# Six transformer layers on one core: V projected once a token, the output projection moved to the body's opening, VectorE's and ScalarE's order rewritten

## The chip, the core and the metric

One core of a Trainium2 chip runs the whole program in one launch. The metric is device time in microseconds, the median of several runs. A profiled execution is one further run with the hardware profiler on. TensorE does matrix products and transposes (as products with an identity), VectorE (DVE), ScalarE (ACT) and GpSimd (POOL) do the rest, SyncE (SP) issues DMAs. Each engine runs its own list of instructions in order and waits on semaphores.

## What is computed

The input x has 8 sequences of 256 tokens of 128 values. First x = x + norm(attention(norm(x))), a global attention of 16 heads, not touched here. Then, on the normed result, six layers:

```
for i in range(6):
    x = attn_layer(shift_tokens(x)) + x      # qkv = x @ Wqkv (128 -> 3*1024); q, k l2-normed, scaled, rotated
    x = ffn_layer(shift_tokens(x)) + x       # layernorm, x @ W1 (gated by gelu), @ W2
```

The attention of a layer is local: 16 heads of 64, blocks of 32 tokens, each block of queries sees its own and the preceding block of keys and values, softmax with a mask, then @ Wo. shift_tokens delays half the channels by one token. At the end a last norm is added to x.

## The kernel before, in words

`build_layers` holds the six layers. Its unit of work is a sequence in a layer; there are 48. Each engine walks a loop of **bodies** (`walk`): body n does, for four sequences at once, stage F of sequence n (project Q and K, rotate, sum squares; and V), stage A of a = n-1 (transpose Q and K, scores, softmax, P·V), stage C of t = n-2 (transpose O, project out, add, mean, deviation, variance) and stage E of r = n-3 (the FFN). Bodies 3 to 47 have all four; the bodies 0 to 2 and 48 to 50 are partial. A layer begins every 8 bodies; there VectorE splits the new QKV weights into a high and a low part (`split`), for products in three passes (`raw`, L1176 to L1178; `values`, L1192 to L1194).

The order inside a body is written out by hand in `step` of each engine:

- **TensorE** opens with `spread_root` (L1276; it waits for the diagonals of the roots, `dg`), then transposes of Q/K (L1203) and of O (L1250), scores, eight raw units, the hidden units of the FFN (L1288), probabilities' transposes (L1221), P·V (L1234), the projection (`project_out`, L1258, all 16 matmuls between two groups of P·V), means, variances, and closes with `values`: eight V units.
- **V** is computed for four overlapping windows of 128 tokens (`NU` = 4), in two halves of the heads, so each token is projected twice: `V[:, u]` holds two pairs of blocks, as P·V reads them. The results go through the two banks of `wide`.
- **VectorE** ends a body with `rotate` (L1006) and `sum_squares` (L1010) of the last raw units and `roots` (L1019 to L102, one chain of 14 or so small instructions with a wait behind each). The next body begins with `diagonals` (L1057) and `norm_x` (L1063, L1064), which `hidden` needs. `center` (L1031, L1032) takes a group's scores to the exponential, `take_o` (L1040, L1041) reads P·V.
- **ScalarE** copies Q/K (L858), O (L882), P (L875) and V (L865) out of PSUM, squares (L849), and does `probs` (exponential, L870) and `gelu` (L895). These two need different tables: a table load (ACT_TABLE_LOAD) stands ahead of the first of one kind after the other. The order of the two kinds in a full body is probs 0, gelu 0, gelu 1, gelu 2, probs 1, probs 2, probs 3.
- **GpSimd** applies the roots to Q and K (`apply_norms`, L819), half of them, then makes the next input's high and low part (`prepare`, L796 to L799), then the other half, then `add_turned` (L810, L811).
- **SP** loads weights: the next layer's QKV weights once VectorE has split the last, Wo, and the FFN's.

The V units of a body and the waits that tie them (L1180):

```
half, u = j // NU, j % NU
if j < 2:
    need(pe, o_read, n * NG)
else:
    pe.wait_ge(v_copied, n * NV + j - 1)
k0 = WIN * BLOCKS[2 * u]
```

Of the kernel before, what the change touches and what calls it, by code (L numbers as in the profile page):

```python
# [18 lines left out]
ALU = mybir.AluOpType  # L19
# [3 lines left out]
P = 128  # L23
# [28 lines left out]
NV = 2 * NU  # L52
NO = 4
# [587 lines left out]
def build_layers(nc, x1, X, idf, idb, stage, w_loaded, w_qkv, qk_scale, w_o, ffn_par, w_1, w_2, rot, w_mask, out):  # L641
# [6 lines left out]
    with ctx:  # L648
# [55 lines left out]
        v_ready, v_copied = sem("v_ready"), sem("v_copied")  # L704
# [12 lines left out]
        CONSTS, FFN_PARTS, WPARTS = 3, 3, 3  # L717
# [37 lines left out]
        def _(sp):  # L755
# [20 lines left out]
        def _(pool):  # L776
# [3 lines left out]
            nc.gpsimd.memset(V[:, :, :, HD:VW], 1.0)  # L780
# [9 lines left out]
            def prepare(n, b):  # L790
# [4 lines left out]
                need_apart(pool, scaled, (n - 1) * NUN + NUN // 2)  # L795
# [45 lines left out]
        def _(act):  # L841
# [18 lines left out]
            def copy_values(n, j):  # L860
# [3 lines left out]
                half, u = j // NU, j % NU  # L864
                nc.scalar.activation(V[:, u, 8 * half:8 * half + 8, 0:HD], wide[:, j % 2, :].rearrange("p (h d) -> p h d", d=HD),  # L865
# [11 lines left out]
            def copy_oT(t, k):  # L877
# [3 lines left out]
                i, c = k // 2, 4 * (k % 2)  # L881
                nc.scalar.activation(OT[:, c:c + 4, P * i:P * i + P], tb[:, (k + 1) % 2, :].rearrange("p (c q) -> p c q", c=4),  # L882
# [7 lines left out]
            def gelu(r, j):  # L890
# [4 lines left out]
                nc.scalar.activation(gl[:, j % 2, :], tb[:, (j + 1) % 2, 0:T], ACT.Gelu, bias=fpar[:, 3 + FC + j:4 + FC + j]).then_inc(gelu_ready, 1)  # L895

            def step(n, b, F, A, C, E):
                a, t, r = n - 1, n - 2, n - 3
                if A:
                    copy_qk(a, 0)  # L900
                    copy_qk(a, 1)
                if C:
                    copy_oT(t, 0)
# [3 lines left out]
                if C:  # L907
                    copy_oT(t, 1)
                    copy_oT(t, 2)
                if F:  # L910
                    square(n, 0)
                if A:
                    copy_qk(a, 4)
                if C:
                    copy_oT(t, 3)
                if A:
                    probs(a, 0)
                if F:
                    square(n, 1)
                if A:  # L920
                    copy_qk(a, 5)
                if E:
                    gelu(r, 0)
                if A:
                    copy_qk(a, 6)
                if E:
                    gelu(r, 1)
                if A:
                    copy_qk(a, 7)
                if F:  # L930
                    square(n, 2)
                if A:
                    copy_pT(a, 0)
# [14 lines left out]
                if F:  # L948
                    square(n, 5)
# [18 lines left out]
        def _(dve):  # L968
            step_v, step_t = Steps(dve, v_step), Steps(dve, t_step)
            V_BODY = 1 + RSQRT_STEPS - 1  # L970
# [14 lines left out]
            def top(l):  # L985
# [513 lines left out]
```

## Time and profile before

| | us |
|---|---|
| median of 3 runs | 2532.76 (2532.32 to 2534.62) |
| the profiled execution: time of the run | 2526.78 |
| its span, first to last instruction | 2524.8 |
| TensorE busy | 2108.4 (84%) |
| VectorE busy | 1880.5 (74%) |
| ScalarE busy | 1362.1 (54%) |
| GpSimd busy | 1081.0 (43%) |

The layers take about 2130 us of the span; the part ahead of them is not touched. An average over the span mixes the parts, so the body is read by itself, in a timeline. A timeline row has the start in us from the span's begin, the duration (of all merged instructions), the engine, the line, the operation, output and input, the count, and in brackets the idle time of the engine before it with what ended it. Matmuls overlap: a row of one lasts beyond the start of the next, so their pace is read from start to start.

### The profile page before, as it was taken

The numbers are of one execution on the slowest core, as the hardware profiler recorded it, in microseconds if no ns is written. First come the engines' busy times: TensorE is split into PE (matmuls) and PEld (weight loads), VectorE is DVE, ScalarE is ACT, GpSimd is POOL, SyncE is SP. The second block draws the span as 40 slices with busy tenths as digits, with TensorE's granted clock in tenths as the row PEclk, the third lists the DMA queues.
The fourth block names the chain that finished last, engine by engine and source line by source line (L and its number), as shares of the span: only waits on it lengthen the run. The fifth ranks groups of instructions, "written<-read, shape, count | busy, mean of one in ns | idle before, by whom it ended". The sixth has DMA issues, their size and how long they took to land.

```text
span 2524.8 us, 85106 instructions
## 1 busy us (share of the span) xinstructions
PE 2108.4 (84%) x33737; PEld 1639.0 (65%) x33929; DVE 1880.5 (74%) x3469; ACT 1362.1 (54%) x2449; POOL 1081.0 (43%) x1385
## 2 busy tenths in 40 slices
PE   5988617889789898789898898987898987989894
PEld 3555405767677777667676777776676766767673
DVE  6898857777777777777777777777777776777764
ACT  3677614555465656455554556564565654555551
POOL 3000006454544545454555445454454545454530
PEclk7687959999999999999999999998999998999997
DMA  1000110000001000000000010000010000000000
GB/s 56 12 27 27 36 38 27 3 0 0 0 2 43 0 0 0 0 8 34 0 0 0 0 43 0 0 0 0 8 34 0 0 0 0 18 0 0 0 1 17
DMA packets 14798, 27.47 MB, mean 11 GB/s; under 512 B 4835, under 2 KB 10382, under 8 KB 13966
## 3 DMA queue, kind: packets, MB, share of 16 engines
q1 hardware_dynamic: 12670, 25.56, 2.9%
q10 hardware_dynamic: 2064, 1.05, 0.1%
q8 instruction: 41, 0.67, 0.1%
q14 instruction: 23, 0.19, 0.0%
HBM read 21.22 MB, written 5.37 MB: 11 GB/s over the span
## 4 chain that ended last, share of the span: by engine, by line
PE 50%; DVE 16%; issue 12%; ACT 5%; POOL 1%; DVEq 1%; DMA 0%; ACTq 0%; SPq 0%; POOLq 0%
PE scb L1214 8%; PE tb L1258 7%; PE wide L1234 6%; DVE nrm L1010 5%; PE wide L1203 4%; PE rawb L1176 4%; PE scb L1221 3%; PE rawb L1178 3%; PE rawb L1177 3%; PE tb L1288 3%; PE tb L1294 2%; PE tb L1289 2%; DVE dg L1057 2%; PE tb L1250 2%; ACT kT L858 2%
## 5 line engine op out<-in xcount | busy, mean ns | idle before, releaser
L810 POOL TENSOR_TENSOR part<-cs 128x256 f32<-128x256 f32 x384 | 279.0, 727 | 836.9 <-DVE cs L1006 834.6
L1006 DVE TENSOR_TENSOR cs<-rawb,rots 128x1024 f32<-128x1024 f32 x384 | 469.7, 1223 | 103.4 <-ACT sq L849 92.8
L849 ACT ACTIVATE sq<-rawb 128x512 f32<-128x512 f32 x384 | 229.2, 597 | 451.9 <-PE rawb L1178 446.9
L819 POOL TENSOR_TENSOR part<-part,nrm 128x512 f32<-128x512 f32 x384 | 397.2, 1066 | 156.3 <-DVE nrm L102 149.3
L865 ACT ACTIVATE V<-wide 128x512 f32<-128x512 f32 x384 | 230.1, 599 | 122.1 <-PE wide L1194 105.7
L1031 DVE TENSOR_REDUCE mx<-scb 128x8 f32<-128x512 f32 x192 | 132.3, 689 | 206.2 <-PE scb L1214 206.2
L811 POOL TENSOR_TENSOR part<-cs 128x256 f32<-128x256 f32 x384 | 280.1, 729 | 0.0
L1214 PE MATMUL scb<-kT,qT 64*32 64x64 f32 x12288 | 211.9, 218 | 65.1 <-ACT kT L858 33.0
L1234 PEld LDWEIGHTS wide<-V,pT 64*32 64x32 f32 x12288 | 185.3, 107 | 89.8 <-issue 89.8
L1234 PE MATMUL wide<-V,pT 64*32 64x65 f32 x12288 | 215.3, 219 | 24.6 <-issue 24.3
L1010 DVE TENSOR_REDUCE nrm<-sq 128x16 f32<-128x1024 f32 x192 | 232.1, 1209 | 0.0
L1203 PE MATMUL wide<-idf,part 128*128 128x128 f32 x1536 | 228.1, 282 | 2.3 <-POOL part L819 2.1
L1214 PEld LDWEIGHTS scb<-kT,qT 64*32 64x32 f32 x12288 | 180.7, 107 | 53.6 <-issue 53.6
L1203 PEld LDWEIGHTS wide<-idf,part 128*128 128x128 f32 x1536 | 181.8, 144 | 37.3 <-POOL part L819 12.6
L1176 PE MATMUL rawb<-wh,xh 128*128 128x512 f32 x384 | 185.7, 484 | 17.8 <-POOL xl L799 12.3
L858 ACT ACTIVATE qT<-wide 128x512 f32<-128x512 f32 x192 | 111.1, 601 | 130.0 <-PE wide L1203 129.9
L1192 PE MATMUL wide<-wh,xh 128*128 128x512 f32 x384 | 171.1, 446 | 3.5 <-DVE O L1041 1.2
L1258 PE MATMUL tb<-OT,wo 128*128 128x256 f32 x768 | 173.7, 379 | 0.0
L882 ACT ACTIVATE OT<-tb 128x512 f32<-128x512 f32 x192 | 117.3, 611 | 87.0 <-PE tb L1250 86.9
L1258 PEld LDWEIGHTS tb<-OT,wo 128*128 128x128 f32 x768 | 142.3, 190 | 17.4
L1178 PE MATMUL rawb<-wh,xl 128*128 128x512 f32 x384 | 152.8, 398 | 0.0
L1194 PE MATMUL wide<-wh,xl 128*128 128x512 f32 x384 | 152.6, 397 | 0.0
(205 smaller groups left out, 4248.7 us busy)
## 6 DMA issues: line engine op xcount, KB each, us to landing
stage<-w_qkv_dram SPq DMA_DIRECT2D x6, 1536.0 KB, 6.7
scratch<-g_osb SPq DMA_DIRECT2D x8, 512.0 KB, 2.6
wo<-w_o_dram SPq DMA_DIRECT2D x6, 512.0 KB, 3.4
w<-w_dram SPq DMA_DIRECT2D x6, 384.0 KB, 3.0
w<-w_dram SPq DMA_DIRECT2D x6, 192.0 KB, 2.8
g_oc<-scratch SPq DMA_DIRECT2D x32, 32.0 KB
g_oden<-inverses SPq DMA_DIRECT2D x32, 32.0 KB
out_dram<-x ACTq DMA_DIRECT2D x1, 1024.0 KB, 5.1
```

The source lines that it names most:

```text
L810: nc.gpsimd.tensor_tensor(dst[:, :, 0, :], c[:, :, 0, :], s[:, :, 1, :], ALU.add)
L811: nc.gpsimd.tensor_tensor(dst[:, :, 1, :], c[:, :, 1, :], s[:, :, 0, :], ALU.add).then_inc(added, 1)
L819: nc.gpsimd.tensor_tensor(p3, p3, nrm[:, 2, UH * u:UH * u + UH].unsqueeze(2).to_broadcast([P, UH, HD]), ALU.mult).then_inc(scaled, 1)
L849: nc.scalar.activation(sq[:, u % RING, :], rawb[:, u % 2, :], ACT.Square).then_inc(squared, 1)
L865: nc.scalar.activation(V[:, u, 8 * half:8 * half + 8, 0:HD], wide[:, j % 2, :].rearrange("p (h d) -> p h d", d=HD), ACT.Copy).then_inc(v_c ...
L1006: nc.vector.tensor_tensor(dst, src, tab, ALU.mult).then_inc(turned, 1)
L1010: nc.vector.tensor_reduce(nrm[:, 0, UH * u:UH * u + 2 * UH], sq[:, u % RING:u % RING + 2, :].rearrange("p k (h d) -> p (k h) d", d=HD), AX ...
L1176: mm(ps, x_hi, wh[:, cols], start=True, stop=False)
L1203: last = nc.tensor.transpose(wide[:, u % 2, P * c:P * c + P], part[:, u, P * c:P * c + P], idf[:])
L1214: last = mm(scb[m0:m0 + WIN, g % 2, KW * at:KW * at + KW], qT[r0:r0 + HD, c, WIN * u:WIN * u + WIN], kT[r0:r0 + HD, c, WIN * u:WIN * u + K ...
L1234: last = mm(wide[q0:q0 + WIN, u // 4, VW * h:VW * h + VW], pT[k0:k0 + KW, g % 2, at // 2, WIN * h:WIN * h + WIN], V[k0:k0 + KW, at // 2, G ...
L1258: last = mm(tb[:, 1, 0:T], wo[:, c, :], OT[:, c, :], start=c == 0, stop=c == QC - 1)
```

## The change

- V is computed once a token: two windows of 128 tokens (`TT` = 2) in two halves, four units in place of eight (`NV` = 4), through the banks of the scores (`scb`) instead of `wide`. ScalarE copies them to `V[:, 1]` and `V[:, 3]`. The two shifted windows, `V[:, 0]` and `V[:, 2]`, are made from these by three DMAs inside SBUF (`move_values`, on SP), which the first P·V waits for (`v_moved`).
- Units 0 and 1 stay at the end of body n; units 2 and 3 stand in body n+1 between the transposes of O, which now open the body (and use `wide`). GpSimd's `prepare` therefore comes after them, ahead of all of `apply_norms`.
- The projection is cut in two halves, before and after the first raw unit; `spread_root` comes after it.
- The splits of a layer's weights move from ahead of the body into it.
- The orders of ScalarE, VectorE and TensorE are rewritten.

```diff
-NV = 2 * NU
+NV = 2 * TT
...
+def layer(l, more):
+    move_values(l * B)
+    if more:
+        sp.wait_ge(w_low, sp.to_reg(WPARTS * (l + 1)))
+        sp.dma_start(stage[:], w_qkv[l + 1]).then_inc(w_loaded, 16)
+    sp.wait_ge(y_ready, sp.to_reg(B * l))
+    sp.dma_start(wo[:], w_o[l]).then_inc(wo_in, 16)
+    move_values(l * B + 1)
+    sp.wait_ge(x_updated, sp.to_reg(B + l * B))
+    load_ffn(l)
+    with sp.Fori(2, B) as b:
+        move_values(l * B + b)
+
+def move_values(n):
+
+    sp.wait_ge(v_copied, sp.to_reg((n + 1) * NV))
+    for dst, src in ((V[WIN:P, 0, :, :], V[0:P - WIN, 1, :, :]), (V[0:WIN, 2, :, :], V[P - WIN:P, 1, :, :]),
+                     (V[WIN:P, 2, :, :], V[0:P - WIN, 3, :, :])):
+        sp.dma_start(dst, src).then_inc(v_moved, 16)
+
 sp.dma_start(wo[:], w_o[0]).then_inc(wo_in, 16)
 load_ffn(0)
-with sp.Fori(1, DEPTH) as l:
-    sp.wait_ge(w_low, sp.to_reg(WPARTS * l))
-    sp.dma_start(stage[:], w_qkv[l]).then_inc(w_loaded, 16)
-    sp.wait_ge(y_ready, sp.to_reg(B * l))
-    sp.dma_start(wo[:], w_o[l]).then_inc(wo_in, 16)
-    sp.wait_ge(x_updated, sp.to_reg(B + l * B))
-    load_ffn(l)
+sp.wait_ge(cleared, 1)
+move_values(0)
+sp.wait_ge(w_low, WPARTS)
+sp.dma_start(stage[:], w_qkv[1]).then_inc(w_loaded, 16)
+with sp.Fori(1, B) as b:
+    move_values(b)
+with sp.Fori(1, DEPTH - 1) as l:
+    layer(l, True)
+layer(DEPTH - 1, False)
...
-    need_apart(pool, scaled, (n - 1) * NUN + NUN // 2)
+    need_apart(pool, added, n * NUN)
...
-    if u == NUN // 2 and F:
+    if u == 0 and F:
...
-    if A:
-        for u in range(NUN // 2):
-            apply_norms(n - 1, u, F)
     if F:
         prepare(n, b)
     if A:
-        for u in range(NUN // 2, NUN):
+        for u in range(NUN):
             apply_norms(n - 1, u, F)
...
 def values(n, l, j):
-    half, u = j // NU, j % NU
+    half, i = j // TT, j % TT
     if j == 0:
         pe.wait_ge(w_low, WPARTS * l + 3)
-    if j < 2:
-        need(pe, o_read, n * NG)
-    else:
+    if j >= 2:
         pe.wait_ge(v_copied, n * NV + j - 1)
-
-    k0 = WIN * BLOCKS[2 * u]
-    x_hi, x_lo = xh[:, k0:k0 + P], xl[:, k0:k0 + P]
-    ps, cols = wide[:, j % 2, :], slice(2 * INNER + UW * half, 2 * INNER + UW * half + UW)
+    x_hi, x_lo = xh[:, WIN + P * i:WIN + P * i + P], xl[:, WIN + P * i:WIN + P * i + P]
+    ps, cols = scb[:, j % 2, :], slice(2 * INNER + UW * half, 2 * INNER + UW * half + UW)
     mm(ps, x_hi, wh[:, cols], start=True, stop=False)
     mm(ps, x_hi, wl[:, cols], start=False, stop=False)
     mm(ps, x_lo, wh[:, cols], start=False, stop=True).then_inc(v_ready, 1)

-def transpose_qk(a, u):
+def transpose_qk(a, u, C):
     pe.wait_ge(scaled, a * NUN + u + 1)
     if u < 2:
-        pe.wait_ge(v_copied, a * NV + NV - 1 + u)
+        if C:
+            pe.wait_ge(ot_copied, (a - 1) * NO + 3 + u)
     else:
         pe.wait_ge(tq_copied, a * NUN + u - 1)
...
-    need(pe, pt_copied, a * NG + g - 1)
+    if g < 2:
+        pe.wait_ge(v_copied, a * NV + 3 + g)
+    else:
+        pe.wait_ge(pt_copied, a * NG + g - 1)
...
-        pe.wait_ge(v_copied, (a + 1) * NV)
         pe.wait_ge(tq_copied, (a + 1) * NUN)
+        wait_apart(pe, cleared, v_moved, 16 * VMOVES * (a + 1))
...
-def transpose_o(t, k, E):
+def transpose_o(t, k):
     if k == 0:
         pe.wait_ge(o_read, (t + 1) * NG)
-        pe.wait_ge(root_ready, t + 2)
-    elif k == 1:
-        need(pe, dev_ready, t)
-        if E:
-            pe.wait_ge(xn_ready, t)
-    else:
+    elif k >= 2:
         pe.wait_ge(ot_copied, t * NO + k - 1)
-    i, c0 = k // 2, 4 * (k % 2)
+    i, c0 = k % 2, 4 * (k // 2)
     for c in range(c0, c0 + 4):
-        last = nc.tensor.transpose(tb[:, (k + 1) % 2, P * (c - c0):P * (c - c0) + P],
+        last = nc.tensor.transpose(wide[:, k % 2, P * (c - c0):P * (c - c0) + P],
                                    O[:, i, 2 * c:2 * c + 2, :].rearrange("p h d -> p (h d)"), idf[:])
     last.then_inc(ot_ready, 1)

-def project_out(t):
-    pe.wait_ge(wo_in, 16 * layers_begun(t + 1))
-    pe.wait_ge(ot_copied, (t + 1) * NO)
-    for c in range(QC):
+def project_out(t, half):
+    if half == 0:
+        pe.wait_ge(wo_in, 16 * layers_begun(t + 1))
+        need(pe, dev_ready, t)
+    pe.wait_ge(ot_copied, t * NO + 2 * half + 2)
+    for c in range(4 * half, 4 * half + 4):
         last = mm(tb[:, 1, 0:T], wo[:, c, :], OT[:, c, :], start=c == 0, stop=c == QC - 1)
-    last.then_inc(y_ready, 1)
+    if half == 1:
+        last.then_inc(y_ready, 1)

...
-    if j < 2:
+    if j == 1:
         if C:
-            pe.wait_ge(ot_copied, (r + 1) * NO + 3 + j)
-    else:
+            pe.wait_ge(xf_ready, r + 2)
+    elif j == 2:
         pe.wait_ge(hid_ready, UP + r * FC + 1)
```

The new orders of a full body, one call after the other (n of F, a of A, t of C, r of E, as in the code; VectorE's splits stand only in a body that begins a layer):

```
TensorE: transpose_o 0; values(a) 2; transpose_o 1; values(a) 3; transpose_o 2, 3; project_out half 0; raw 0;
  project_out half 1; spread_root; raw 1; transpose_qk 0, 1; hidden 0; transpose_qk 2, 3; hidden 1; raw 2; scores 0;
  transpose_qk 4, 5; hidden 2; scores 1; raw 3; transpose_qk 6, 7; means; transpose_probs 0; ffn_out; weigh_values 0;
  raw 4; scores 2; transpose_probs 1; weigh_values 1; scores 3; raw 5; transpose_probs 2; variances; weigh_values 2;
  raw 6; transpose_probs 3; weigh_values 3; raw 7; values(n) 0, 1
ScalarE: copy_oT 0; copy_values(a) 2; copy_oT 1; copy_values(a) 3; copy_oT 2, 3; square 0, 1; copy_qk 0, 1; gelu 0;
  copy_qk 2, 3; gelu 1; square 2; copy_qk 4, 5; probs 0; gelu 2; copy_qk 6, 7; probs 1; square 3; copy_pT 0; square_dev;
  square 4; copy_pT 1; probs 2; square 5; copy_pT 2; probs 3; square 6; copy_pT 3; square 7; copy_values(n) 0, 1
VectorE: diagonals; split 0; scale_rotation; rotate 0; norm_x; rotate 1; add_attention; sum_squares 0; split 1, 2;
  gate 0, 1; rotate 2; center 0; gate 2; center 1; rotate 3; sum_squares 2; deviate; take_o 0; add_ffn; rotate 4;
  center 2; take_o 1; center 3; rotate 5; sum_squares 4; take_o 2; rotate 6; take_o 3; rotate 7; sum_squares 6; roots
```

## Rows read from the trace of the kernel before

**Rows 1.** The page's part 2, granted TensorE clock in 40 slices of the span, tenths.
```profile
PEclk7687959999999999999999999998999998999997
```
**Rows 2.** Busy time by stretch: us, PE, PEld, DVE, ACT, POOL, granted clock, DMA.
```profile
1041.20:1087.40 46.20, 39.59 (x668) 31.76 (x672) 34.77 (x57) 24.21 (x42) 19.15 (x26) 0.96 0.00 0
...
1129.74:1172.07 42.33, 38.17 (x668) 30.33 (x672) 31.80 (x53) 24.09 (x42) 21.47 (x29) 1.00 0.15 51
```
**Rows 3.** Timeline of TensorE, one full body and the next one's start.
```profile
1136.23 0.60 PE L1203 MATMUL wide<-idf,part 128*128 128x128 f32 x4
1136.67 0.60 PE L1250 MATMUL tb<-idf,O 128*128 128x128 f32 x4
...
1153.04 3.62 PE L1258 MATMUL tb<-OT,wo 128*128 128x256 f32 x16
1156.59 1.11 PE L1234 MATMUL wide<-V,pT 64*32 64x65 f32 x64
...
1164.05 0.48 PE L1192 MATMUL wide<-wh,xh 128*128 128x512 f32 x1
...
1170.32 0.40 PE L1194 MATMUL wide<-wh,xl 128*128 128x512 f32 x1
1172.07 0.71 PE L1276 MATMUL tb<-dg,ones 128*128 128x128 f32 x4 [1.36 <-DVE dg L1057]
```
**Rows 4.** Timeline of VectorE, the same body.
```profile
1141.48 0.68 DVE L1031 TENSOR_REDUCE mx<-scb 128x8 f32<-128x512 f32 x1
...
1161.54 1.22 DVE L1006 TENSOR_TENSOR cs<-rawb,rots 128x1024 f32<-128x1024 f32 x1
...
1165.19 1.21 DVE L1010 TENSOR_REDUCE nrm<-sq 128x16 f32<-128x1024 f32 x1
...
1169.49 0.23 DVE L102 SCALAR_TENSOR_TENSOR nrm<-nrm 128x66 f32<-128x66 f32 x1
1170.28 1.74 DVE L1057 TENSOR_SCALAR dg<-idf,nrm 128x128 f32<-128x128 f32 x2 [0.56 <-DVE nrm L102]
```
**Rows 5.** Timeline of ScalarE, the same body.
```profile
1136.51 0.60 ACT L849 ACTIVATE sq<-rawb 128x512 f32<-128x512 f32 x1 [0.18 <-PE rawb L1178]
...
1138.96 0.62 ACT L858 ACTIVATE qT<-wide 128x512 f32<-128x512 f32 x1
1139.60 1.28 ACT L895 ACT_TABLE_LOAD   x1
1140.89 0.48 ACT L895 ACTIVATE gl<-tb,fpar 128x256 f32<-128x256 f32 x1
```
**Rows 6.** Timeline of ScalarE, the program's first table load and one in the tail.
```profile
0.75 1.28 ACT L320 ACT_TABLE_LOAD   x1 [0.75 <-PEq L1492]
11.97 1.91 ACT L320 ACTIVATE g_pr<-g_th 128x2048 f32<-128x2048 f32 x1 [9.94 <-DVE g_th L115]
...
2472.47 1.28 ACT L895 ACT_TABLE_LOAD   x1 [0.45 <-PE tb L1289]
```
**Rows 7.** Timeline of GpSimd, the first body again: `prepare` and what follows it.
```profile
1131.88 0.39 POOL L796 CAST xh<-X 64x256 fp32r x1 [0.27 <-POOL part L819]
...
1134.35 4.05 POOL L819 TENSOR_TENSOR part<-part,nrm 128x512 f32<-128x512 f32 x4
```
**Rows 8.** Timeline of TensorE, body 1: transposes of P, then P·V.
```profile
410.40 0.60 PE L1221 MATMUL scb<-idf,pr 128*128 128x128 f32 x4
411.79 1.11 PE L1234 MATMUL wide<-V,pT 64*32 64x65 f32 x64 [0.78 <-issue]
```
**Rows 9.** Timeline of TensorE, behind long waits: a layer's begin, the tail.
```profile
1058.67 0.70 PE L1288 MATMUL tb<-xn,w 128*128 128x256 f32 x2 [1.98 <-DVE hid L1068]
...
2489.08 1.22 PE L1276 MATMUL tb<-dg,ones 128*128 128x128 f32 x4 [3.02 <-DVE dg L1057]
...
2494.11 1.06 PE L1289 MATMUL tb<-xn,w 128*128 128x256 f32 x2
```
**Rows 10.** The page's part 6, a DMA issue: KB each, us to landing.
```profile
wo<-w_o_dram SPq DMA_DIRECT2D x6, 512.0 KB, 3.4
```

More of the change, by code:

```diff
@@ L894, in gelu @@
                 act.wait_ge(hid_ready, UP + r * FC + max(j - 1, 0))
-                nc.scalar.activation(gl[:, j % 2, :], tb[:, (j + 1) % 2, 0:T], ACT.Gelu, bias=fpar[:, 3 + FC + j:4 + FC + j]).then_inc(gelu_ready, 1)
+                nc.scalar.activation(gl[:, j % 2, :], tb[:, j % 2, 0:T], ACT.Gelu, bias=fpar[:, 3 + FC + j:4 + FC + j]).then_inc(gelu_ready, 1)
             def step(n, b, F, A, C, E):
                 a, t, r = n - 1, n - 2, n - 3
+                if C:
+                    copy_oT(t, 0)
+                if A:
+                    copy_values(a, 2)
+                if C:
+                    copy_oT(t, 1)
+                if A:
+                    copy_values(a, 3)
+                if C:
+                    copy_oT(t, 2)
+                    copy_oT(t, 3)
+                if F:
+                    square(n, 0)
+                    square(n, 1)
                 if A:
@@ L932, in step @@
                 if A:
[L933 removed]
+                    copy_qk(a, 4)
+                    copy_qk(a, 5)
+                    probs(a, 0)
                 if E:
@@ L940, in step @@
                 if A:
+                    copy_pT(a, 0)
+                if C:
+                    square_dev(t)
+                if F:
+                    square(n, 4)
+                if A:
                     copy_pT(a, 1)
@@ L943, in step @@
                 if F:
-                    square(n, 4)
+                    square(n, 5)
                 if A:
@@ L952, in step @@
                     copy_pT(a, 3)
-                if C:
-                    square_dev(t)
                 if F:
                     square(n, 7)
-                    for j in range(NV):
-                        copy_values(n, j)
+                    copy_values(n, 0)
+                    copy_values(n, 1)
             walk(act, top, step)
@@ L993, in top, with diagonals @@
                 last.then_inc(rot_ready, 1)
-                split(l, 1)
                 dve.wait_ge(wmask_ready, 1)
                 wait_apart(dve, cleared, rot_ready, l + 1)
+            def diagonals(r):
+                for i in range(TT):
+                    last = nc.vector.tensor_scalar(dg[:, i, :], idf[:], nrm[:, 2, NORMS + i:NORMS + i + 1], None, ALU.mult)
+                last.then_inc(dg_ready, 1)
             def rotate(n, u):
@@ L1052, in deviate @@
                 dve.wait_ge(mean_ready, t + 1)
-                nc.vector.tensor_tensor(dev[:], xf[:], tb[:, 0, 0:T], ALU.subtract).then_inc(dev_ready, 1)
-            def diagonals(r):
-                for i in range(TT):
-                    last = nc.vector.tensor_scalar(dg[:, i, :], idf[:], nrm[:, 2, NORMS + i:NORMS + i + 1], None, ALU.mult)
-                last.then_inc(dg_ready, 1)
+                nc.vector.tensor_tensor(dev[:], xf[:], tb[:, 1, 0:T], ALU.subtract).then_inc(dev_ready, 1)
             def norm_x(r):
@@ L1108, in step @@
                     sum_squares(n, 2)
+                if C:
+                    deviate(t)
+                if A:
+                    take_o(a, 0)
                 if E:
                     add_ffn(r, br)
+                if F:
+                    rotate(n, 4)
                 if A:
+                    center(a, 2)
                     take_o(a, 1)
@@ L1337, in step @@
                 if A:
-                    transpose_probs(a, 0)
+                    scores(a, 0)
+                    transpose_qk(a, 4, C)
+                    transpose_qk(a, 5, C)
                 if E:
@@ L1341, in step @@
                 if A:
-                    weigh_values(a, 0)
-                    scores(a, 2)
+                    scores(a, 1)
                 if F:
@@ L1350, in step @@
                 if A:
+                    weigh_values(a, 0)
+                if F:
+                    raw(n, l, 4)
+                if A:
+                    scores(a, 2)
+                    transpose_probs(a, 1)
                     weigh_values(a, 1)
@@ L1353, in step @@
                 if F:
-                    raw(n, l, 4)
+                    raw(n, l, 5)
                 if A:
@@ L1361, in step @@
                 if F:
-                    raw(n, l, 5)
                     raw(n, l, 6)
@@ L1371, in step @@
                     raw(n, l, 7)
-                if C:
-                    variances(t)
-                if F:
-                    for j in range(NV):
-                        values(n, l, j)
+                    values(n, l, 0)
+                    values(n, l, 1)
             pe.wait_ge(wmask_ready, 1)
```

158 lines of the change are left out of this document (69 added, 89 removed).

## The prediction, made before the changed kernel ran

> **What bounds the kernel now.** I began with the clock line of the page: apart from the opening attention part and the five places where a layer begins, the granted clock is 9 or more tenths [rows 1], so the layers run at the upper level, 2.4 GHz. Then the list of starts of L1276, TensorE's first instruction in a full body: it comes every 42.33 us. There are 45 full bodies (n = 3 to 47), 1905 us of the 2524.8 us span, so a change is worth what it saves in one body times 45. The table by stretches for one of them says TensorE 38.17 us busy, VectorE 31.80, ScalarE 24.09, GpSimd 21.47 at clock 1.00 [rows 2]: TensorE is nearest to its end but idles some 4 us. The timeline of TensorE shows where: the body opens with 1.36 us of waiting for the diagonals, and the eight V units that close it take 6.5 us, 24 matmuls from first to last [rows 3]. VectorE's timeline shows the other half of that seam: the last rotation, the last sum of squares (L1010), the root chain to L102, and the diagonals, which start 0.56 us after it and take 1.74 for two [rows 4]. So two things share the body's end: V work on TensorE, and a serial root chain that it only partly covers.
>
> **The change part by part.** I count t from the loop's turn on TensorE in a full body. Paces are start to start: a group of four transposes 0.44 (L1203 to L1250), a V or raw unit 0.74, the projection 3.55 for sixteen, so 1.75 a half, a group of P·V 1.1 as recorded, 1.05 as a pace [rows 3]; ScalarE starts 0.18 after the modelled end of a matmul, about 0.27 after its pace ends, and a 512-wide ACTIVATE takes 0.60 [rows 5].
>
> *V once a token.* Four units instead of eight: half of 6.5 us, 3.25 us less TensorE work. The four ScalarE copies that go (0.60 each) were beside it. In their place come three DMAs a body on SP's queue, some 0.93 MB. No row shows a transfer inside SBUF; the nearest is 512 KB in 3.4 us [rows 10], so between 3.4 and three of these one after the other, 10; I take 6, the same rate for 0.93 MB. They start when the fourth V copy is done (t = 3.5) and are wanted by the first P·V (t = 25), so I take nothing. On SP they stand ahead of the next layer's weight loads and the loads ahead of them; each of these waits for something older in the body, so nothing is late by it.
>
> *The opening.* Two V units stay at the end, so the last raw unit ends 1.5 us before t = 0. From there: its square 0.97 with the handoffs, rotation 1.13 to 1.15, sum of squares and roots 4.53 (from the start of L1010 at 1165.19 to the end of the last L102 at 1169.72) [rows 4]: roots at 5.15, diagonals at 5.15 + 0.56 + 1.74 = 7.45. TensorE meanwhile has four groups of O transposes, two V units and half the projection: 1.76 + 1.48 + 1.75 = 5.0. Its loop turn is hidden in the trace; it lies between 0 and the 1.36 of waiting, and I take 0.4, from VectorE's 0.56 at the same seam less a usual handoff. So TensorE is at the first raw unit at 5.4. GpSimd may prepare that input only after the last V unit has read the old one (t = 2.76 + 0.27); it takes 2.4 from the first cast to the next work [rows 7]: 5.45. Raw to 6.2, the other half to 7.95, the spread of the roots to 8.5: the diagonals are there, and the 1.36 us wait is gone. Second raw unit 9.25, two groups of Q/K transposes 10.13. VectorE rotates first (to 8.45), then the norm (1.3): 10.1. So the hidden unit runs 10.13 to 11.0.
>
> *The middle.* Here ScalarE's new order decides. Before, the exponential of group 0 came ahead of all three Gelus and the others behind them: two table loads a body. Now it is Gelu, Gelu, exponential, Gelu, exponential: four. A load takes 1.28, and the ACTIVATE after it starts 1.29 after the load [rows 5]. Does a load wait for the data of its ACTIVATE? The first one of the program ran at 0.75, its ACTIVATE at 11.97 after 9.94 us of waiting; one in the tail, where the Gelu has three waits, came only after TensorE [rows 6]. The exponential has a single wait, as the first had, so I let it load early; the other case is the upper bound. Then: copies of Q/K to 11.1, load to 12.4, Gelu 0 to 12.9, two copies, Gelu 1 (hidden unit 1 waits for the added attention at 12.5) 14.3, square 2 15.0. VectorE: rotation 2 from 15.07, the centring of group 0 (0.7 + 0.7 [rows 4]) from 16.2 to 17.6. ScalarE has loaded by 18.55; exponential 19.2, load 20.5, Gelu 2 21.0; VectorE's gate 21.5 and, behind it in its queue, centring 1 22.9; ScalarE's load is done at 23.3, exponential 1 23.9, square 3 24.4, copy of P of group 0 24.9. P·V 0 starts at 25.0. TensorE had all the rest done at 23.0: a new wait of 2.0 us. What is queued behind it is the next raw unit and scores 2; behind VectorE's wait for Gelu 2 (17.6 to 21.1) stand centring 1 and rotation 3.
>
> *The second half.* VectorE then has no gap: rotation 3 at 24.5, sum, deviation, O of group 0, the FFN sum, rotation 4, centring 2, O 1, centring 3, rotation 5, sum, O 2: 12.3 us, to 36.85. TensorE follows with a bare transposes-to-P·V step three times; in the second body, where nothing lies between, that is 1.39 from start to start, 0.95 of it waiting [rows 8]. Copy of P of group 3 at 37.3, P·V 3 to 38.45, last raw unit 39.2, two V units 40.7.
>
> *The sum.* 40.7 against 42.33: of the 3.25 + 1.36 us that go some 3 are given back (2.0 ahead of P·V 0, about 1 in smaller waits), and 1.63 a body stays. Times 45: 73 us. At a layer's begin the same splits stand at other places on VectorE (one ahead of the first rotation, two after the first sum, all exposed in part); that body took 46.20 [rows 2] and I let its surplus stand, within 2 us each. First and last bodies: earlier projection helps the tail, the added loads and the later Q/K transposes cost as much; taken as nothing, 5 us to either side. The profiled execution took 2526.78 us, 1.98 more than its span; the median of the runs is 2532.76, 5.98 above it. 2526.8 - 73 = 2453.4 for such an execution, **2459** for the median.
>
> Bounds in a body: loop turn 0 or 1.36 instead of 0.4 (40.4 to 41.6); loads that wait, 42.25; handoffs 0.05 shorter on some ten steps of the chain, 40.2.
>
> **Table switches by rule and by row.** The trace shows the next ACTIVATE 0.01 us after the load's end and the load 0.02 after the ACTIVATE before it [rows 5]. The Trainium skill, "ScalarE: Activation LUTs", section "What ACT_TABLE_LOAD costs", counts a drain of about 1380 ns besides the 1283 ns load, and under "Table sets: the hidden batching unit" advises doing all calls of one set before those of another, which speaks against this order. By its 2.66 us a switch the two added ones would cost some 2.7 us a body more than by the rows and the sum would be about 2580, an estimate from that page; the rows show the load alone, and I keep to them.
>
> **The rivals.**
> *Loads wait for their data.* Then exponential 0 ends at 19.75 and exponential 1 at 25.5, and P·V 0 starts at 26.5: body 42.25, 4 us saved in all, 2529 (2520 to 2538). For it: the tail's load [rows 6]. Against: it had other waits before it. 0.12.
> *The clock falls.* Place: the 2.0 us wait ahead of P·V 0, in every body. After 3.02 us of idling the spread took 1.22 instead of 0.71 [rows 3, 9], the lower level (1.2 GHz), and a pair was still at 1.06 some 5 us later. Half speed over 4 to 6 us of work that TensorE has lined up there costs 2 to 3 us: body 42.7 to 43.7, 2550 to 2595, slower. Against: after 1.98 us of waiting in a body that begins a layer, the matmuls went on at full speed, 0.70 for a pair with its start-up [rows 9]. It decides if the wait comes out longer than that 1.98, after which the rows still show full speed. 0.11.
> *A switch drains the engine.* As a mechanism here: ScalarE stands still for another load's length, 1.3, at each of the two added switches on the chain exponential 0, Gelu 2, exponential 1: body 43.3, about 2577. Rows show no such gap. 0.03. This is the case of the page named above.
> *The V moves are late.* They would have to take over 21 us; each us more costs 45. Slower. 0.02.
> *The waits are shorter than I count.* TensorE's own work is 34.8 us a body now (38.17 less 3.3); if half of the 5.9 us of waiting that I find goes, 38 us: 2335 to 2420. 0.09.
>
> **How the numbers follow.** Forecast 0.63, at 40.2 to 41.6 a body, layer begins and ends included 2425 to 2505. With rivals at 0.12, 0.11, 0.03, 0.02 and 0.09 the sum is 1. The range 2405 to 2560 takes in nearly all of the forecast (0.62), the waiting loads (0.12) and the near ends of the clock (0.04) and of the short waits (0.02), 0.80; the drain, the late moves and the far ends stay outside. About 0.2% (5 us) is what a measurement of this kernel can tell from no change. Faster by more: 0.63 less 0.01, 0.09 and 0.06 of the waiting loads, 0.77; within: 0.06; slower: 0.11 + 0.03 + 0.02 and a rest of 0.01, 0.17.
>
> **What would show it.** Right: starts of the first O transposes 40.7 apart; no wait of TensorE for the diagonals; 12 V matmuls a body; about 92 more table loads of 1.28; a wait of about 2 us ahead of P·V 0, ended by ScalarE's copy of P; VectorE idle some 3.5 us ahead of the gate of Gelu 2. Wrong: a load of the exponential that starts after the centring; pairs of matmuls at 1.06 behind P·V 0; P·V 0 released by a DMA; a body under 39 or over 42.

## The result, and the profile after

The changed kernel takes 2571.65 us (median of 4 runs, 2569.24 to 2576.07) beside 2533.69 us (2532.32 to 2536.52) for the kernel before on the same chip: ratio 1.0150, interval 1.0133 to 1.0168. It is slower by 38 us; 2459 was forecast, and the upper end of the range was 2560. The profiled execution of after took 2576.07 us with a span of 2574.3, 49.5 more than the span before; it is more than the 38 since this execution was the longest of its four and the profiled one of before, 2526.78, shorter than its median.

The starts of TensorE's spread of the roots (L1301 now) tell where. Regular bodies (the full ones, without the two at the begin of each of five layers), 42.33 us apart before, come in two kinds: 11 of 34 take 42.2 to 42.4 us and 23 take 43.7 to 43.9. The account, in us against before: the 34 regular bodies 33 more; the five pairs of bodies at a layer's begin 18 (496.2 in all, 477.9 before); the way to the first full body 6 (spread at 481.54, 475.18 before); the tail 8 less (88.8 for the last three, 96.6 before). That makes 49 of the 49.5.

Two parts of the page of after: the granted clock in 40 slices, which answers to [rows 1], and the moves of V, three a body; then SP's issue of the three in one body.

```profile
PEclk8877658999899999999999899999999998999997
...
V<-V SPq DMA_DIRECT2D x96, 390.0 KB, 3.7
...
V<-V SPq DMA_DIRECT2D x48, 130.0 KB, 3.5
...
1194.89 2.01 SPq L784 DMA_DIRECT2D V<-V  x3
```

A move lands 3.5 to 3.7 us after its issue. The three are issued one after the other within 2.0 us, so all are in some 5.7 us after the first issue (6 was taken), by 1200.6, and this body's P·V 0 starts at 1218.37. TensorE in a slower body of after, from the opening to P·V 0 and behind it (timeline; t = 0 is the start of the first transposes, 1148.05):

```profile
1148.05 0.60 PE L1270 MATMUL wide<-idf,O 128*128 128x128 f32 x4
...
1153.71 0.47 PE L1201 MATMUL rawb<-wh,xh 128*128 128x512 f32 x1 [0.62 <-POOL xl L824]
...
1156.61 0.71 PE L1301 MATMUL tb<-dg,ones 128*128 128x128 f32 x4 [0.24 <-DVE dg L1018]
...
1158.77 0.67 PE L1313 MATMUL tb<-xn,w 128*128 128x256 f32 x2
...
1161.83 0.70 PE L1313 MATMUL tb<-xn,w 128*128 128x256 f32 x2 [1.08 <-DVE xf L1071]
...
1174.56 1.11 PE L1259 MATMUL wide<-V,pT 64*32 64x65 f32 x64 [2.06 <-issue]
...
1175.99 0.63 PE L1202 MATMUL rawb<-wl,xh 128*128 128x512 f32 x1
...
1177.42 1.93 PE L1239 MATMUL scb<-kT,qT 64*32 64x64 f32 x64
```

The next body, a faster one (t = 0 at 1191.79), at the same place:

```profile
1218.37 1.11 PE L1259 MATMUL wide<-V,pT 64*32 64x65 f32 x64 [2.06 <-issue]
...
1219.76 0.39 PE L1202 MATMUL rawb<-wl,xh 128*128 128x512 f32 x1
...
1220.55 1.10 PE L1239 MATMUL scb<-kT,qT 64*32 64x64 f32 x64
```

Both wait the same 2.06 us ahead of P·V 0, as all full bodies do. Behind it the first runs the same work at 0.63 a matmul and 1.93 for the scores, the second at 0.39 and 1.10. By stretch (us, PE, PEld, DVE, ACT, POOL, granted clock, DMA), from P·V 0 to the next transposes of P:

```profile
1174.56:1179.29 4.73, 4.73 (x133) 3.42 (x133) 4.35 (x7) 1.01 (x2) 1.61 (x3) 0.64 0.11 14
1218.37:1221.57 3.20, 3.20 (x132) 2.47 (x132) 3.17 (x7) 0.90 (x2) 1.43 (x2) 1.00 0.00 0
```

Granted clock 0.64 and 1.00: most of the first stretch runs at the lower level, 1.2 GHz. It takes 1.53 us longer, which is the whole difference between the two kinds of body.

So there are two questions: why two bodies in three lose 1.5 us, and why the body that loses nothing takes 42.25 us and not the 40.7 of the forecast. VectorE at the seam (timeline of after; it answers to [rows 4]) bears on the second:

```profile
1193.63 0.40 DVE L1042 TENSOR_SCALAR nrm<-nrm 128x64 f32<-128x64 f32 x1
...
1194.86 0.30 DVE L101 SCALAR_TENSOR_TENSOR nrm<-nrm 128x66 f32<-128x66 f32 x1
...
1195.90 0.63 DVE L101 SCALAR_TENSOR_TENSOR nrm<-nrm 128x66 f32<-128x66 f32 x1
1196.57 0.66 DVE L102 SCALAR_TENSOR_TENSOR nrm<-nrm 128x66 f32<-128x66 f32 x1
...
1197.78 0.23 DVE L102 SCALAR_TENSOR_TENSOR nrm<-nrm 128x66 f32<-128x66 f32 x1
1198.57 1.80 DVE L1018 TENSOR_SCALAR dg<-idf,nrm 128x128 f32<-128x128 f32 x2 [0.56 <-DVE nrm L102]
...
1204.26 0.28 DVE L1070 COPY xf<-X 64x256 f32 x1
1204.55 1.04 DVE L1071 COPY xf<-X 64x256 f32 x1
```

and GpSimd in the same time:

```profile
1194.61 0.47 POOL L821 CAST xh<-X 64x256 fp32r x1 [0.62 <-PE scb L1215]
...
1195.68 0.77 POOL L823 TENSOR_TENSOR xl<-X,xh 64x256 fp32r<-64x256 f32 x1 [0.15 <-POOL xh L822]
1196.50 0.64 POOL L824 TENSOR_TENSOR xl<-X,xh 64x256 fp32r<-64x256 f32 x1
1198.25 8.24 POOL L844 TENSOR_TENSOR part<-part,nrm 128x512 f32<-128x512 f32 x8 [1.11 <-DVE nrm L102]
```

From the start of L1042 to the end of the last L102 it is 4.38 us. Steps of 0.23 take 0.63 and 0.66 while GpSimd runs `prepare`. They are not slowed at random: the step that begins at 1195.90, inside GpSimd's L823, ends at 1196.53, 0.08 behind it (1196.45); the next begins inside L824 and ends 0.09 behind that; the one of 0.30 ends 0.08 behind L821. All 185 steps of L101 and L102 in this trace that begin while a GpSimd instruction runs end 0.08 to 0.09 behind it, and none of the others takes over 0.23. The second of two equal copies of x takes 1.04 beside the norms, the first 0.28. In before GpSimd stood still during nearly all of the chain (1166.43 to 1169.72):

```profile
1169.89 4.05 POOL L819 TENSOR_TENSOR part<-part,nrm 128x512 f32<-128x512 f32 x4 [3.12 <-DVE nrm L102]
```

ScalarE in the middle of the body, with the three loads on the way to P·V 0:

```profile
1210.46 1.28 ACT L892 ACT_TABLE_LOAD   x1
1211.76 0.64 ACT L892 ACTIVATE pr<-pr 128x512 f32<-128x512 f32 x1
1212.41 1.28 ACT L917 ACT_TABLE_LOAD   x1
1213.70 0.47 ACT L917 ACTIVATE gl<-tb,fpar 128x256 f32<-128x256 f32 x1
...
1215.17 1.28 ACT L892 ACT_TABLE_LOAD   x1
1216.47 0.63 ACT L892 ACTIVATE pr<-pr 128x512 f32<-128x512 f32 x1
...
1217.48 0.59 ACT L897 ACTIVATE pT<-scb 128x512 f32<-128x512 f32 x1
```

### The profile page after: what moved, and what is told of

It is laid out like the page before. It is cut to its first block, busy times and chain, and to the rows that moved or that the text cites. A ratio compares the mean times of both kernels' runs of the same rounds, so it can differ in the third digit from the quotient of the medians.

```text
span 2574.3 us, 84262 instructions
## 1 busy us (share of the span) xinstructions
PE 2061.8 (80%) x33353; PEld 1599.7 (62%) x33353; DVE 1960.9 (76%) x3469; ACT 1374.5 (53%) x2349; POOL 1085.1 (42%) x1387
## 4 chain that ended last, share of the span: by engine, by line
PE 46%; issue 15%; DVE 10%; ACT 9%; POOL 4%; DVEq 1%; ACTq 0%; POOLq 0%; DMA 0%; SPq 0%
PE wide L1259 9%; PE scb L1239 6%; PE rawb L1201 5%; PE rawb L1203 3%; PE rawb L1202 3%; PE tb L1319 3%; ACT sq L871 2%; DVE dg L1018 2%; PE scb L1246 2%; DVE xf L1071 2%; PE scb L1235 2%; ACT L917 2%; PE scb L1215 2%; PE scb L1213 1%; PE wide L1270 1%
## 5 line engine op out<-in xcount | busy, mean ns | idle before, releaser
L1201 PE MATMUL rawb<-wh,xh 128*128 128x512 f32 x384 | 204.3, 532 | 94.2 <-DVE wl L1004 52.9
L1239 PEld LDWEIGHTS scb<-kT,qT 64*32 64x32 f32 x12288 | 195.8, 114 | 59.8 <-issue 59.8
L1239 PE MATMUL scb<-kT,qT 64*32 64x64 f32 x12288 | 227.8, 228 | 0.0
L1225 PE MATMUL wide<-idf,part 128*128 128x128 f32 x1536 | 206.1, 278 | 1.1 <-POOL part L844 0.7
L1086 DVE SCALAR_TENSOR_TENSOR hid<-tb,fpar,gl 128x256 f32<-128x256 f32 x144 | 68.8, 481 | 174.2 <-ACT gl L917 170.6
L1280 PE MATMUL tb<-OT,wo 128*128 128x256 f32 x768 | 189.4, 392 | 0.0
L1201 PEld LDWEIGHTS rawb<-wh,xh 128*128 128x128 f32 x384 | 75.8, 197 | 141.2 <-issue 106.8
L1203 PE MATMUL rawb<-wh,xl 128*128 128x512 f32 x384 | 162.7, 424 | 0.0
L1202 PE MATMUL rawb<-wl,xh 128*128 128x512 f32 x384 | 162.0, 422 | 0.0
L897 ACT ACTIVATE pT<-scb 128x512 f32<-128x512 f32 x192 | 113.9, 593 | 80.3 <-PE scb L1246 80.3
```

What stands on the lines that cost most here:

```text
L1201: mm(ps, x_hi, wh[:, cols], start=True, stop=False)
L1202: mm(ps, x_hi, wl[:, cols], start=False, stop=False)
L1203: mm(ps, x_lo, wh[:, cols], start=False, stop=True).then_inc(raw_ready, 1)
L1225: last = nc.tensor.transpose(wide[:, u % 2, P * c:P * c + P], part[:, u, P * c:P * c + P], idf[:])
L1239: last = mm(scb[m0:m0 + WIN, g % 2, KW * at:KW * at + KW], qT[r0:r0 + HD, c, WIN * u:WIN * u + WIN], kT[r0:r0 + HD, c, WIN * u:WIN * u + K ...
L1280: last = mm(tb[:, 1, 0:T], wo[:, c, :], OT[:, c, :], start=c == 0, stop=c == QC - 1)
```

## The experiments

Twelve kernels ran. "Bodies" are the regular ones, by the starts of the spread; ratios are to the kernel before on the same chip. Each kernel starts from after unless said otherwise. In the code cuts the conditions on F, A, C and E are mostly left out, and `...` stands for lines left out.

**1. Gelu 2 ahead of exponential 0** on ScalarE: one switch of tables there and one back, and no load between Gelu 2 and the second exponential.

```
     copy_qk(a, 5)
-    probs(a, 0)
     gelu(r, 2)
+    probs(a, 0)
     copy_qk(a, 6)
```

> One line of ScalarE's order is moved: Gelu 2 ahead of the exponential of group 0, so a body has two table loads again instead of four. Theory (the loss is the chain exponential 0, load, Gelu 2, gate 2, centring 1, load, exponential 1, copy of P, which holds P.V 0 back by 2.06 us, and the clock falls behind that wait): 46 and 47 table loads, P.V 0 some 2.3 us earlier in its body, the wait ahead of it under 0.5 us, no body of 43.8 us any more, all near 40; about 2425 us, 0.94 of the changed kernel. Rival (the second half, VectorE's, sets the body, and the loads are beside it): body 42.3 or 43.8 as now, over 2520 us.

Measured 2425.36 us, ratio 0.9576 (0.9558 to 0.9593), as expected; the regular bodies take 39.9 to 40.1, but for the first (42.2). TensorE ahead of P·V 0:

```profile
1201.88 1.11 PE L1260 MATMUL wide<-V,pT 64*32 64x65 f32 x64 [0.31 <-issue]
```

The wait of 2.06 is 0.31, and with it went both the fallen clock and 2.3 us of the body that had kept its clock. This one call, and with it two table loads a body, turns the change from 38 us slower to 109 us faster than before (2534.62 in these runs).

**2. Raw unit 4 three times over, ahead of P·V 0**: TensorE works through its wait. Raw 4 also moves ahead of P·V 0.

```
+    raw(n, l, 4, 3)
     weigh_values(a, 0)
-    raw(n, l, 4)
```

> TensorE does the raw unit 4 three times over instead of once, and ahead of P.V 0 instead of behind it: 2.2 us of matmuls stand where it waits 2.06 us now, 1.5 us of them pure waste. Theory (two of three bodies take 43.8 instead of 42.3 because the clock falls behind that wait): granted clock 1.00 in all bodies, no body of 43.8, all 42.0 to 42.6; about 2515 us. Rival (the alternation comes from somewhere else, such as the V transfers or the order on GpSimd): bodies of 43.8 stay and the time is 2570 us or more.

Measured 2496.14 us, ratio 0.9839 (0.9807 to 0.9871), bodies 41.35 to 41.54, one kind only. That is some 19 us less than expected, 0.8 a body under the faster ones of after. Two things were changed at once, the idle time and raw 4's place, so experiment 5 parts them: the place is worth the 0.8.

**3. GpSimd prepares the next input only after the roots.**

```
     if F:
+        if A: pool.wait_ge(root_ready, n)
         prepare(n, b)
```

> GpSimd waits for the roots before it makes the next input; before, this ran beside VectorE's root chain, which takes 4.38 us from its first to its last instruction instead of 3.29 in the kernel before. Theory (the two engines hinder each other): the chain is back at 3.3 us although the V transfers run as before; since the first raw unit now waits for GpSimd some 2 us longer, the body gets about 1 us longer, 2600 to 2620 us. Rival (the V transfers inside SBUF slow VectorE): the chain stays at 4.3 us or more.

Measured 2730.84 us, ratio 1.0779 (1.0748 to 1.0809), bodies 44.3 to 49.2: dearer than expected. Raw 0 now waits for GpSimd (3.56 us in the body below), and the mean granted clock is 0.90, 0.917 in after. What it was for shows in VectorE's timeline:

```profile
1247.42 0.40 DVE L1044 TENSOR_SCALAR nrm<-nrm 128x64 f32<-128x64 f32 x1
...
1250.48 0.23 DVE L102 SCALAR_TENSOR_TENSOR nrm<-nrm 128x66 f32<-128x66 f32 x1
1251.27 0.70 DVE L1020 TENSOR_SCALAR dg<-idf,nrm 128x128 f32<-128x128 f32 x2 [0.56 <-DVE nrm L102]
```

With GpSimd still, every step is back at 0.23, the chain takes 3.29 us (1250.71 less 1247.42) and the two diagonals 0.70 in place of 1.80. The moves of V are issued within that chain, at 1248.69, as in after. The stretching is GpSimd's, not the moves'.

**4. GpSimd's norm unit 6 waits for VectorE's copies of x.**

```
 def apply_norms(a, u, F, C):
...
+    if u == 6 and C: pool.wait_ge(xf_ready, a)
```

> GpSimd waits with unit 6 of the norms until VectorE has copied x for the mean (its second copy, L1071, takes 1.04 us beside GpSimd's norms, 0.29 in the kernel before). Theory (the same hindrance): L1071 takes 0.3 us, hidden unit 1 waits 0.35 instead of 1.08 us, and since ScalarE's Gelu 1 waits for it now by 0.6 us, a body is 0.5 us shorter; about 2545 us. Rival (slow for another reason, or Gelu 1 has another late input): L1071 unchanged, or changed and no time with it, 2565 to 2575 us.

Measured 2532.89 us, ratio 0.9989 (0.9974 to 1.0003), some 12 us less than expected. Four bodies of five take 41.4 to 41.5 and one (7 of 34) some 43.1, with the fallen clock. The copy is short again and the body that keeps its clock is 0.8 us shorter:

```profile
1190.57 0.28 DVE L1072 COPY xf<-X 64x256 f32 x1
1190.87 0.29 DVE L1073 COPY xf<-X 64x256 f32 x1
```

TensorE's wait ahead of P·V 0 is still 2.06 us in every body, and yet the clock falls behind it in one body of five here and in two of three in after.

**5. Throw-away matmuls alone**: three passes of raw 4's matmuls (nine) into its bank ahead of P·V 0, with no semaphore raised; raw 4 itself stays where it was.

```
+    fill(n, l)
     weigh_values(a, 0)
     raw(n, l, 4)
```

> The kernel after, with three throw-away passes of raw unit 4's matmuls ahead of P·V 0, in the time that PE waits there; raw unit 4 itself stays behind P·V 0. No result changes and nothing moves for any other engine, so the only thing taken away is PE's idle time. If the alternation of the bodies (42.2-42.4 in one of three, 43.7-43.9 in two of three) is the clock that falls behind that wait, all regular bodies come to 42.2-42.5, without slow transposes behind P·V 0, and the kernel to 2520-2535 us. If the slower bodies come from something else (the transfers of V, GpSimd beside VectorE), the alternation stays and the time is 2565 us or more.

Measured 2542.98 us, ratio 1.0028 (1.0015 to 1.0041), all regular bodies 42.2 to 42.4. P·V 0 in one of them, and the stretch of that whole body:

```profile
1165.32 1.11 PE L1270 MATMUL wide<-V,pT 64*32 64x65 f32 x64
```

```profile
1147.38:1189.66 42.28, 37.28 (x665) 30.45 (x669) 33.30 (x54) 24.40 (x40) 21.76 (x29) 1.00 0.13 36
```

There is no wait ahead of it, the granted clock is 1.00, the alternation is gone, and nothing but TensorE's idling was taken away: the clock is shown to be the 1.5 us. The total lies 8 us above the expected band. In the profiled execution, against that of before, the bodies at a layer's begin take 12 us more (98.1 a pair, 95.6 before), which the band had not counted, and the way to the first full body 11, which no experiment explains.

**6. V once a token alone**: the kernel before with four V units at the body's end, the three moves, and all its own orders.

```
-NV = 2 * NU
+NV = 2 * TT
...
-    pe.wait_ge(v_copied, (a + 1) * NV)
     pe.wait_ge(tq_copied, (a + 1) * NUN)
+    wait_apart(pe, cleared, v_moved, 16 * VMOVES * (a + 1))
```

> The kernel before with V once a token alone: four V units at the end of a body in place of eight, the three transfers, all orders of before kept. Theory: the chain of VectorE (turn of raw 7, sum of squares, roots, diagonals) ends the body of before at the same moment as V does, so that PE's 3.2 us less of V become a wait for the diagonals at the head of the body (1.36 us before, about 4.5 now), regular bodies stay at 42.0-42.5 or become longer by a fallen clock behind that wait (43.5-45), and the time is 2520-2640 us. Rival: V is what the body waits for; bodies fall to about 39.2 and the time to about 2390 us.

Measured 2624.32 us, ratio 1.0366 (1.0338 to 1.0394), bodies 44.4 but for the first. TensorE at the seam, and the granted clock ahead of it, behind it and later:

```profile
1168.57 1.22 PE L1300 MATMUL tb<-dg,ones 128*128 128x128 f32 x4 [4.68 <-DVE dg L1081]
```

```profile
1163.90:1168.50 4.60, 0.00 (x0) 0.00 (x0) 3.75 (x11) 0.60 (x1) 2.11 (x3) 0.76 0.60 170
1168.57:1174.77 6.20, 5.54 (x28) 5.39 (x29) 0.83 (x2) 3.32 (x6) 5.53 (x8) 0.63 0.09 23
1174.77:1180.17 5.40, 5.25 (x90) 4.45 (x92) 2.81 (x4) 3.54 (x8) 3.31 (x5) 1.00 0.00 0
```

Halving V saves nothing by itself: the wait for the diagonals grows from 1.36 us [rows 3] to 4.68, the 3.3 us that V gave up, and the body is 2.1 us longer besides, with the granted clock at 0.63 for 6.2 us behind the wait. V on TensorE was a cover for VectorE's chain.

**7 and 8. The repairs together**: experiments 1 and 4 in one; then raw 4 once, ahead of P·V 0, besides:

```
+    raw(n, l, 4)
     weigh_values(a, 0)
-    raw(n, l, 4)
```

> The kernel after with Gelu 2 ahead of exponential 0 and GpSimd's norm unit 6 behind VectorE's copy of x. If the two waits are independent, the 0.7-0.8 us a body that the second gave alone come off the 40.0 of the first: bodies 39.2-39.4, about 2388-2400 us. If in the faster body hidden 1 is no longer what is late, or GpSimd's later units hold something else, bodies stay at 40.0 and the time at 2420-2430 us.

> The same with raw unit 4 moved ahead of P·V 0. With the wait there gone already it fills nothing on PE; it starts the turn of raw 4 earlier. If VectorE's second half bounds the body it gains up to 0.8 us a body (about 2355-2365 us); if PE bounds it, nothing (2390-2400 us, or the same as the run without it).

Measured 2399.12 us (0.9461, 0.9435 to 0.9488), bodies 39.2 to 39.35: the two add up, 0.75 on top of 2.3. And 2374.19 us (0.9368, 0.9331 to 0.9405), bodies 38.7 to 38.9 (in each of the two all but the first): half a us more, between the 0.8 and the nothing of the expectation. The eighth is the fastest version that ran, 160 us under before.

**9. One Newton step less** in the root chain of experiment 5's kernel (the kernel leaves that step out).

```
-    rsqrt(nc, step_v, v, s, y, root_ready)
+    rsqrt(nc, step_v, v, s, y, root_ready, NEWTON - 1)
```

> The kernel after with the throw-away passes ahead of P·V 0 (clock kept, regular bodies 42.2-42.3) and one of the three Newton steps of the root chain left out: three operations of 0.26 us start to start, 0.78 us, nothing else. If the root chain, made 1.1 us longer by GpSimd's preparing beside it, stands on the path of the body, bodies come to 41.4-41.6 and the kernel to 2505-2510 us. If raw unit 0 (waiting for GpSimd) or V on TensorE hides it, bodies stay at 42.2-42.3 and the time at 2540 us; something between says how much slack the chain has.

Measured 2576.06 us, ratio 1.0157 (1.0118 to 1.0196), bodies 42.3 to 42.5 and 43.9 to 44.1: neither theory. VectorE's copies of x in a slower body, and TensorE behind them:

```profile
1256.65 0.97 DVE L1070 COPY xf<-X 64x256 f32 x1
1257.63 1.04 DVE L1071 COPY xf<-X 64x256 f32 x1
```

```profile
1258.73 1.00 PE L1324 MATMUL tb<-xn,w 128*128 128x256 f32 x2 [1.88 <-DVE xf L1071]
1259.53 1.06 PE L1325 MATMUL tb<-xn,w 128*128 128x256 f32 x2
```

The chain ended earlier, so the norms began earlier and met both copies. Hidden unit 1 waits 1.88 us in place of 1.08, which eats the gain, and the clock falls there now in 22 of 34 bodies: a pair of its matmuls takes 1.06, 0.59 in after.

**10. The opening's V units one place earlier** (and ScalarE's copies of them), in experiment 8's kernel.

```
-    transpose_o(t, 0); values(a, l, 2); transpose_o(t, 1); values(a, l, 3)
+    values(a, l, 2); transpose_o(t, 0); values(a, l, 3); transpose_o(t, 1)
```

> The fastest so far (Gelu 2 ahead of exponential 0, norm unit 6 behind the copy of x, raw unit 4 ahead of P·V 0) with the two V units of the opening each one group of O transposes earlier (V, O, V, O in place of O, V, O, V), so that GpSimd can prepare the next input 0.4 us earlier. If the path at the body's seam runs over V unit 3, GpSimd's preparing and raw unit 0, as the chain shows, bodies fall from 38.75 by 0.3-0.5 us and the time to 2350-2362 us. If VectorE's root chain and diagonals hold the seam, nothing changes (2370-2380 us).

Measured 2380.74 us (0.9389, 0.9353 to 0.9426), bodies 38.75 to 38.95 as in experiment 8. Raw 0 waits for GpSimd no longer, where it waited 0.6 to 0.8, and TensorE waits the longer for the diagonals (0.31 to 0.50, 0.24 in experiment 8). GpSimd's preparing does not hold the seam, though the chain that ended last ran over it.

**11. Experiments 5, 4 and 9 in one**: the clock kept, the copies out of the norms' way, one Newton step left out.

> The run before with one Newton step less had its gain taken back: GpSimd's norms started earlier and so met both copies of x in place of one. Here the same kernel (throw-away passes, one Newton step left out) has GpSimd's norm unit 6 wait for the copies. With all three Newton steps the copies' wait alone gave bodies of 41.43 to 41.54. If the root chain is on the path one for one, they come to 40.7 (0.78 less) and the time to about 2470 us; if it has slack they stay at 41.4-41.5 (about 2505 us).

Measured 2481.53 us (0.9782, 0.9740 to 0.9824), bodies 40.8 to 41.1, mostly 40.9 to 41.1, against the 41.4 to 41.5 of experiment 4 where the clock was kept: 0.45 to 0.5 of the 0.78 taken away comes off. The chain is on the path, with some 0.3 us of slack.

**12. GpSimd's norms after the diagonals**, in experiment 8's kernel.

```
+    if u == 0 and E: pool.wait_ge(dg_ready, a - 1)
```

> The fastest so far with GpSimd's first norm unit waiting until VectorE has written the two diagonals. They took 1.80 us beside the norms and 0.70 us in the run where GpSimd stood still there. If the seam is VectorE's chain, 1.0 us comes off each body of 38.75 (37.7, about 2330 us), as long as the Q/K transposes, which wait for the norms about 1 us later, have that slack. If they have not, TensorE waits for GpSimd's norms ahead of the first transposes and the body stays at 38.7 or grows (2370-2400 us).

Measured 2389.26 us (0.9421, 0.9384 to 0.9459), bodies 38.9 to 39.45 but for the first: no gain. The diagonals got short, and the norms, now later, met the next work:

```profile
1213.49 0.48 DVE L1023 TENSOR_SCALAR dg<-idf,nrm 128x128 f32<-128x128 f32 x2 [0.56 <-DVE nrm L102]
...
1216.05 1.20 DVE L1087 TENSOR_SCALAR xn<-t,fpar 128x256 f32<-128x256 f32 x1
...
1218.81 0.48 DVE L1075 COPY xf<-X 64x256 f32 x1
1219.31 1.04 DVE L1076 COPY xf<-X 64x256 f32 x1
```

The second norm step takes 1.20 (0.57 in after), the copies 1.52 together, and TensorE waits ahead of the hidden units. GpSimd's 8 us of norms have to lie beside something of VectorE's; a wait only chooses beside what.

## Why the prediction was wrong

*What held.* V takes 12 matmuls a body and its moves are hidden. TensorE waits for the diagonals by only 0.24 in nearly all regular bodies, 0.40 at most. The table loads number 185 in place of 93, each of 1.28 with its ACTIVATE 0.01 behind. The load of the second exponential started at 1215.17, while VectorE's centring for it ran until 1216.02 (0.69 from 1215.33): it does not wait for its data. So that rival fell, and that its 26.5 for P·V 0 and its 42.25 a body are what the bodies with the clock kept show is chance: their 1.5 us come from the opening. The wait ahead of P·V 0 is 2.06 us (2.0 forecast); its row names no releaser ("issue"), but ScalarE's copy of P ended 0.30 ahead of P·V 0 (1218.07). VectorE's wait ahead of Gelu 2's gate is 3.44 (3.5 forecast). From P·V 0 to the next body's first transposes (1234.07) the faster body takes 15.7 us, as forecast (25.0 to 40.7).

*Where the miss lies.* The profiled execution exceeds the 2453.4 forecast for it by 122.6 us: some 53 are the opening of the 34 regular bodies, 35 their fallen clock (23 times 1.53), 35 the ten bodies at the layers' begins, and the two ends of the program cancel.

*First failure: the durations of the opening.* Until P·V 0 it took 26.5 us (1174.56 less 1148.05), not 25.0. The step "roots at 5.15, diagonals 7.45" was made from [rows 4], where GpSimd stood still at that time; but `prepare` was being moved into just that time, which the same paragraph says (GpSimd done at 5.45). The chain came out at 4.3 to 4.4, not 3.29, and the diagonals ended 1.0 us late (rotation 0, which follows them, starts at t = 8.43). The spread, which the forecast has over at 8.5, started at 8.56: 0.2 of that is raw 0, which waited for GpSimd and came at 5.66, not 5.45, the rest the diagonals. Hidden unit 0 came at 10.72, not 10.13: 0.6 late. Then the 12.5 for hidden unit 1 leaves the copies of x no more than what they took before, 0.29 each; beside the norms, moved next to them, they added 0.75, and hidden unit 1 came at 13.78, not 12.5. From there everything runs 1.3 to 1.5 late. Experiment 4 gave 0.8 us of it back and experiment 11 showed that the chain is on the path. The Trainium skill, "SBUF — State Buffer", section "Who interferes with whom", says that GpSimd and VectorE share one pair of ports, held for a whole instruction, so that of two instructions that need it the later stands still. The trace agrees: the steps that met `prepare` ended 0.08 to 0.09 behind the GpSimd instruction they met, and a copy of 0.29 that meets a norm unit of 1.03 takes 1.04. Two small steps of the paragraph were off without weight: the loop's turn, taken at 0.4, is nothing (the transposes at 1148.05 start 0.23 behind the last V matmul, its usual pace), and 7.45 with a rotation of 1.13 is 8.6, not 8.45, which with 1.3 is 9.9, not 10.1.

*Second failure: the clock.* The forecast found the wait, its place and its length, and named the fallen clock behind it, and then gave that 0.11. Its ground was that after 1.98 us of waiting the matmuls went on at full speed, one row [rows 9], read rightly but taken as the point that decides; and the forecast's own wait, 2.0, already lay at it. There is no such point in these runs: behind the same 2.06 us the clock fell in 23 bodies of 34 in after and in 7 of 34 in experiment 4, and behind 1.88 us it fell in 22 of 34 in experiment 9. The size was nearer than the chance: 1.5 us in two bodies of three, where 2 to 3 in every body was the rival's price. Experiment 5 shows it alone: 42.2 to 42.4 in all regular bodies once TensorE had something to do.

*Third failure: a layer's begin.* Its surplus was let stand "within 2 us each". A pair of such bodies takes 3.7 us more than before in after (18.3 for five), and 2.5 more in experiment 5, where the forecast's saving of 1.63 in each body would have made it 3.3 less. TensorE waits twice for the moved splits:

```profile
1062.16 0.77 PE L1201 MATMUL rawb<-wh,xh 128*128 128x512 f32 x1 [7.31 <-DVE wl L1004]
...
1075.15 0.47 PE L1201 MATMUL rawb<-wh,xh 128*128 128x512 f32 x1 [2.17 <-DVE wl L1004]
```

In before it waited once there, 7.65 us for the diagonals. The granted clock over such a pair is 0.91 in experiment 5 and 0.96 in before. How the loss divides between the splits and the clock was not tried.

*The table order.* The forecast saw four loads in place of two and priced what they delay, 2 us of TensorE's waiting, but as a part of the sum and not as the thing that decides it. The Trainium skill, "ScalarE: Activation LUTs", section "Table sets: the hidden batching unit", advises doing all calls of one set together, and experiment 1 bears the advice out, 146 us under after. Its drain of 1380 ns, in "What ACT_TABLE_LOAD costs", is in no row here: the ACTIVATE starts 0.01 us behind the load, and that its sum of about 2580 came near the measured time is chance.

## What to carry to other kernels

A duration belongs to what the neighbouring engines did when it was taken: where a change moves GpSimd's work beside VectorE's, price the steps of both anew, from rows where the two run together. A wait of TensorE of some 2 us is not only its own length; look at the granted clock behind it, and count on that loss in many of the bodies. Before work is taken off the engine that bounds a loop, ask what that work covered, since here half of V came off and the wait under it grew by the same 3.3 us; and order ScalarE's calls so that functions of one table stand together, first of all on the chain that another engine waits for.

## What was not expected of the hardware

The same wait of 2.06 us lets the clock fall in some bodies and not in others of one execution, two in three, in a nearly fixed pattern; what tells these bodies apart stays open. Filling the wait with throw-away matmuls paid: 9 matmuls a body whose results nobody reads made the kernel 29 us faster than after (2542.98 against 2571.65, run beside the same kernel before, at 2534.3 and 2533.7). And beside GpSimd, the steps of VectorE's root chain were not slowed evenly but held up until GpSimd's instruction was over: steps of one shape took 0.23, 0.30 or 0.66, by how much of that instruction was left.
